# Last stage of a two-layer kernel: base rows loaded tile by tile, another order of gathers and of the fill

### Which function is being tuned?

```python
# x: (4, 512, 512); two layers, each added to x
x = x + ffn0(cond0(x, side, side, ...))   # router, top 2 of 16 experts, plus a shared expert
x = x + ffn1(cond1(x, side, side, ...))   # the last stage of the kernel
def ffn1(x):                              # on the mixed rows
    h = gelu(silu(bitlinear158(x, w1, b1)))   # 512 -> 2048, rms_norm, 8-bit rows, ternary weights
    return bitlinear158(layer_norm(h, ln_g, ln_b), w2, b2)   # 2048 -> 512
```

### Which lines change?

Base rows come in one load per tile; from tile 4 on a load waits until gather 1 of the tile four before has landed. Gather 0 runs three tiles ahead of gather 1, where it was four, and each step on POOL computes the pair's `rstd1` before its gathers, where it did so after them. VectorE clears the bias rows and makes the other constants. ACT's order in the steps before 0 is by tile.

```diff
-            FIRST, LAST = -LEAD - 6, NT + 2
+            FIRST, LAST = -LEAD - 5, NT + 2
-            loads = [(0, 1), (1, 2), (2, 4), (4, 8), (8, NT)]
@@ sync
-                def base(n):
-                    a, b = loads[n]
-                    sp.dma_start(x1[:, a:b], yshared[a:b].rearrange("t p c -> p t c")).then_inc(s[f"base_in{n}"], 16)
+                def base(t):
+                    if t >= RING:
+                        sp.wait_ge(s[f"gathered1{t % RING}"], 16 * (t // RING))
+                    sp.dma_start(x1[:, t], yshared[t]).then_inc(s[f"base_in{t % RING}"], 16)
...
-                base(2)
+                for t in range(2, RING):
+                    base(t)
                 sp.dma_start(lng_sb[:], lng.to_broadcast([P, INNER])).then_inc(s["rows_in"], 16)
                 sp.dma_start(lnb_sb[:], lnb.to_broadcast([P, INNER])).then_inc(s["rows_in"], 16)
-                base(3)
-                sp.wait_ge(s["gathered11"], 16)
-                base(4)
                 for t in range(FIRST, LAST + 1):
+                    if t + LEAD + 7 >= RING and there(t + LEAD + 7):
+                        base(t + LEAD + 7)
                     if there(t - 3):
                         store(t - 3)
@@ gpsimd
-                    for n, (a, _) in enumerate(loads):
-                        if t == a and k == 0:
-                            pool.wait_ge(s[f"base_in{n}"], 16)
+                    if k == 0:
+                        pool.wait_ge(s[f"base_in{t % RING}"], 16 * (t // RING + 1))
...
-                    if there(t + LEAD + 6):
-                        gather(t + LEAD + 6, 0)
-                    if there(t + LEAD + 2):
-                        gather(t + LEAD + 2, 1)
-                    if t == FIRST:
-                        pool.memset(braw[:], 0.0).then_inc(s["filled"], 1)
...
-                    g = t + LEAD - 1
                     if there(g) and g % 2:
...
                         pool.tensor_tensor(rstd1[:, v], ms1[:, v], half[:, v], ALU.pow).then_inc(s["rstd1"], 1)
+                    if there(t + LEAD + 5):
+                        gather(t + LEAD + 5, 0)
+                    if there(t + LEAD + 2):
+                        gather(t + LEAD + 2, 1)
                     if there(t):
                         add_b2(t)
@@ scalar, in step(t)
+                    if t < 0:
+                        quantised(t + 2)
+                        turned(t + 2)
+                        first_tanh(t + 1)
+                        squared(t + LEAD - 1)
+                        gated(t + LEAD)
+                    else:
+                        squared(t + LEAD - 1)
+                        quantised(t + 2)
...
@@ vector, in step(FIRST)
+                        dve.memset(braw[:], 0.0).then_inc(s["filled"], 1)
+                        dve.memset(f32(acols[:]), 0.0).then_inc(s["filled"], 1)
+                        dve.memset(half[:], -0.5).then_inc(s["filled"], 1)
+                        dve.tensor_copy(ident_h[:], ident[:]).then_inc(s["filled"], 1)
```

More of the change, by code:

```diff
@@ L1266, in step @@
                                            ALU.mult, ALU.mult).then_inc(s["beta"], 1)
-                    if there(t + LEAD + 6):
-                        gather(t + LEAD + 6, 0)
-                    if there(t + LEAD + 2):
-                        gather(t + LEAD + 2, 1)
-                    if t == FIRST:
-                        pool.memset(braw[:], 0.0).then_inc(s["filled"], 1)
[L1273 to L1276, removed]
+                    g = t + LEAD - 1
+                    if g == 1:
                         pool.wait_ge(s["filled"], 4)
-                    g = t + LEAD - 1
                     if there(g) and g % 2:
@@ L1297, in turned_half, with squared, quantised, gated @@
                     act.activation(hqT[:, t % 2, h * n:(h + 1) * n], ps_k[:], ACT.Copy, bias=-ROUND16).then_inc(s["hqT"], 1)
+                def squared(g):
+                    if there(g):
+                        act.wait_ge(s["z1"], 2 * g + 1)
+                        wait(act, s["sq1"], g)
+                        act.activation(junk1[:], z1[:, g % RING], ACT.Square, scale=0.5, accum_out=col(ssq, g)).then_inc(s["sq1"], 1)
+                def quantised(v):
+                    if there(v):
+                        act.wait_ge(s["stat"], STATS * group_of[v] + 2)
+                        wait(act, s["x_turned"], v)
+                        act.activation(xq[:], z1[:, v % RING], ACT.Copy, bias=ROUND16, scale=col(quant1, v)).then_inc(s["xq"], 1)
+                def gated(v):
+                    if there(v):
+                        act.wait_ge(s[f"gathered1{v % RING}"], 16 * (v // RING + 1))
+                        wait(act, s["z1"], 2 * v - 3)
+                        act.activation(sig[:, v % 2], x1[:, v], ACT.Tanh, scale=0.5).then_inc(s["sigx"], 1)
+                def first_tanh(v):
+                    if there(v):
+                        act.wait_ge(s["up_done"], v + 1)
+                        wait(act, s["hq"], v - 1)
+                        wait(act, s["sq"], v - 1)
+                        act.activation(hid5[:, v % 2], ps_i[:], ACT.Tanh, scale=col(halfalpha, v)).then_inc(s["tanh"], 1)
+                def turned(v):
+                    if there(v):
+                        act.wait_ge(s["x_turned"], v + 1)
+                        wait(act, s["up_done"], v - 1)
+                        act.activation(xqT[:, v % 2], ps_q, ACT.Copy, bias=-ROUND16).then_inc(s["xqT"], 1)
+                        act.activation(arow[:, v % 2], ps_a, ACT.Copy).then_inc(s["xqT"], 1)
                 def step(t):
@@ L1312, in step @@
                         act.activation(col(msv, t), col(vsum, t), ACT.Copy, bias=EPS, scale=1.0 / INNER).then_inc(s["mid"], 1)
[L1313 to L1338, removed]
+                    if t < 0:
[7 more added lines that the diff above has]
+                        quantised(t + 2)
+                        if there(t - 1):
+                            turned_half(t - 1, 0)
+                        gated(t + LEAD)
+                        first_tanh(t + 1)
+                        turned(t + 2)
```

### Where does the old version spend its time?

How to read it: one execution, slowest core, us unless ns; L and a number is a source line. 1 busy time by engine, 2 the same in 40 slices (tenths; PEclk the granted TensorE clock), 3 DMA queues, 4 the chain that set the end, 5 groups by cost and what they waited for, 6 DMA issues and landing times. The chain is left out here.

```text
span 1140.0 us, 15398 instructions
## 1 busy us (share of the span) xinstructions
PE 796.3 (70%) x3931; PEld 613.3 (54%) x3949; DVE 895.7 (79%) x924; ACT 524.6 (46%) x881; POOL 492.1 (43%) x382
## 2 busy tenths in 40 slices
PE   1019849778999489859849759889810567778875
PEld 1017537557676378748749658678710233444432
DVE  6999984987831189989989979999921489888895
ACT  3335533323111344453534525454211588888994
POOL 3864313413257442454272554463034565544342
PEclk9999879889999789988979869999965689888898
DMA  3328862420034735747645557464157434321122
GB/s 117 103 83 238 225 196 79 130 83 1 19 136 170 256 116 171 206 137 191 200 159 163 176 162 232 157 196 142 39 176 174 61 50 74 65 55 41 35 47 56
DMA packets 67898, 145.88 MB, mean 128 GB/s; under 512 B 7363, under 2 KB 7363, under 8 KB 67587
## 3 DMA queue, kind: packets, MB, share of 16 engines
q1 hardware_dynamic: 56262, 120.07, 33.1%
q0 software_dynamic: 11584, 25.19, 11.5%
HBM read 103.77 MB, written 45.65 MB: 131 GB/s over the span
## 5 line engine op out<-in xcount | busy, mean ns | idle before, releaser
L1115 PE MATMUL ps<-wuh,ah 128*128 x376 | 138.1, 367 | 71.5 <-POOL wul L860 68.2
L860 POOL TENSOR_TENSOR wul<-rawu,wuh 128x704 f32 (+1 forms) x64 | 116.4, 1847 | 126.1 <-ACT wuh L919 126.1
L1115 PE MATMUL ps<-wul,ah 128*128 x376 | 130.5, 347 | 0.0
L1115 PE MATMUL ps<-wuh,al 128*128 x376 | 130.2, 346 | 0.0
L1115 PEld LDWEIGHTS ps<-wuh,ah 128*128 128x128 f32 x376 | 78.6, 209 | 84.1 <-issue 84.0
L864 POOL TENSOR_TENSOR wdl<-rawd,wdh 128x512 f32 (+3 forms) x48 | 69.2, 1469 | 93.4 <-ACT wdh L927 93.4
L1243 POOL DMA_INDIRECT x<-yslots,slot x32 | 52.4, 1639 | 81.4 <-DMA x<-yshared 74.4
L663 PE MATMUL ps_u<-xh,s13h 128*128 128x512 f32 (+1 forms) x192 | 79.8, 415 | 0.0
L950 ACT ACTIVATE gatev<-ps 128x352 f32<-128x352 f32 x47 | 21.6, 460 | 125.8 <-PE ps L1115 57.2
L1115 PEld LDWEIGHTS ps<-wul,ah 128*128 128x128 f32 x376 | 78.8, 210 | 0.0
L1115 PEld LDWEIGHTS ps<-wuh,al 128*128 128x128 f32 x376 | 78.3, 208 | 0.0
(11 more groups left out here) (214 smaller groups left out, 2414.9 us busy)
## 6 DMA issues: line engine op xcount, KB each, us to landing
rawu<-w SPq DMA_DIRECT2D x64, 352.0 KB, 4.0
rows_in<-xrows SPq DMA_DIRECT2D x47, 256.5 KB, 3.5
yslots<-y_sb SPq DMA_DIRECT2D x47, 256.0 KB, 3.0
xrows<-zero SPq DMA_DIRECT2D x9, 1282.5 KB, 11.4
k_in<-kT SPq DMA_DIRECT2D x32, 256.0 KB, 3.4
raw<-wp SPq DMA_DIRECT2D x16, 512.0 KB, 5.9
rawd<-w SPq DMA_DIRECT2D x32, 256.0 KB, 4.1
piece<-wp SPq DMA_DIRECT2D x16, 512.0 KB, 5.5
```

The costliest lines, as they stand in the source:

```text
L860: pool.tensor_tensor(buffer(wul, n, j), rawu[:, j], f32(buffer(wuh, n, j)), ALU.subtract).then_inc(s["pool_lo"], 1)
L1115: last = pe.matmul(ps[:, p, 0:F], l_[:, p, c], r_, start=(c == 0 and k == 0), stop=(c == CK - 1 and k == 2))
```

### What were the times without the change?

| | |
|---|---|
| profiled execution | 1141.7 us, its span 1140.0 us |
| busy over the span | PE 70%, DVE 79%, ACT 46%, POOL 43% |
| stage begins (first instruction on DVE) | 834.83 us |
| DVE busy, 840 to 880 us | 5.36 us of 40 |
| DVE busy, 920 to 1110 us | 168.83 us of 190 |
| last normalisation (`hid`, DVE L1436), 16 times | from 909.0 to 1119.9 us |

### Faster or slower?

Change in run time: +0.42%.

The changed kernel takes 1147.93 us (median of 20 runs, 1142.49 to 1151.53), beside 1142.47 us (1137.43 to 1149.91) for the kernel before: a ratio of 1.0042, 95% interval 1.0026 to 1.0059, so 3.0 to 6.7 us slower. It lies inside the range that was forecast, on the other side of the time before.

A forecast was written before the change was run, and what follows sets the result against it. It took VectorE, about 14 us a tile behind the fill, as the bound, so only the first normalisations or later VectorE stalls move the end: 1142 - 4 (fill) + 2 (late store) = 1140 us, range 1130 to 1149.

The forecast's parts named there:

- the ring in the fill: Last stage's fill: base row t waits for gather 1 of tile t-4, gather 0 for that row; 10.2 us a turn.
- the late store: SyncE's queue: tile 0's store stands behind base row 15's load, would land near 979.5 us; costs up to 2.5 us.
- both terms of its sum: The fill's gain, entered as -4 us, and the late store's cost, entered as +2 us, on 1142 us.
- the first scales (`rstd1`) of the first two tiles come 10 us earlier: GpSimd in the fill: with the large base loads gone, first rstd1 near 878 us instead of 887.86 us.
- gather 1 of tile 0 was to land 16 us into the stage: Start of the ring in the fill: this gather should land near 851 us, base row 6 then near 874 us.
- the layer norm's scale (`rstd`) of tile 0 therefore comes hardly earlier: GpSimd's step 0, three turns further: rstd of tile 0 near 908 us, against 907.75 us before.
- Of the 10 us, 4 us are left: Fill: most of the 10 us is lost again; 4 us kept, since 5.2 us was measured under heavy transfers.
- The store of tile 0 waits and costs up to 2.5 us, entered as 2: SyncE's queue: base row 15's load waits for gather 1 of tile 11, landing near 976.3 us, ahead of this store.
- sooner than was read: VectorE in the later part: it was said to want tile 0's output buffer near 977 us.
- Behind the fill VectorE sets the pace: After the fill: VectorE, 89% busy, sets about 14 us a tile; only first normalisations or later stalls move the end.
- The rival of a ring that turns in 11 us or more: Fill under contention: rstd of tiles 0 and 1 4 to 6 us late, about 1150 us; no separate chance given.

### Why was the prediction wrong?

The changed kernel took 3.0 to 6.7 us more than the kernel before, by the interval. The main cause: on SyncE's queue the load of the last base row (tile 15) stands ahead of the store of tile 0 and waits for gather 1 of tile 11. The store left 29 us after its data was written (945.02 and 974.03 us), and VectorE waited 3.5 us for that output buffer, which tile 2 needs. With the store put ahead of the load the kernel took 1142.56 us, ratio 1.0008 (0.9992 to 1.0023) to the kernel before, and with only the first store held back in the kernel before it took 1146.37 us, ratio 1.0028 (1.0012 to 1.0044). The prediction was 1140 us, 2 us less than before. It had both mechanisms, the ring in the fill and the late store, but sized both terms of its sum wrongly, and so the sign came out wrong.

- The large base loads go, and the first scales (`rstd1`) of the first two tiles come 10 us earlier: right in kind. They came 7.7 us earlier, 45.4 us into the stage against 53.1. The ring started late: gather 1 of tile 0 was to land 16 us into the stage and landed at 19.1 us, because it took 8.2 us and not 5.2, beside the two 1 MB loads of the layer norm's rows.
- A ring (base load, gather 0, gather 1, and on to the base load four tiles later) takes 10.2 us a turn, and the layer norm's scale (`rstd`) of tile 0 therefore comes hardly earlier: right. A turn took 9.8 us, and `rstd` of tile 0 came 74.1 us into the stage against 73.0 before. At tile 4 both kernels stood at 129.3 us.
- Of the 10 us, 4 us are left, since a gather's 5.2 us to landing was measured under heavy transfers: this term failed, and its reason was a misreading. The 5.2 us is a median over 22 gathers of the kernel before, 16 of which had no large load beside them and took 4.5 to 5.6 us; the six that had one took 8.3 to 10.1 us. So there was nothing to win on that ground: in the ring of the changed kernel a gather took 5.0 us (median of 16), and the fill gave 0 us. With the store alone put ahead of the load, the stage took 305.0 us against 305.2 before.
- The store of tile 0 waits and costs up to 2.5 us, entered as 2: right in place, too small in size. The wait was 3.5 us in one trace and 3.4 us in another. The store took 3.4 us to free the buffer, right behind a load, where the same store with no load ahead took 2.2 us; and VectorE wanted the buffer at 973.9 us, 141.9 us into the stage, some 0.4 us sooner than was read.
- The sum should have been 0 and +3.5 instead of -4 and +2. The stage of the profiled execution grew by just that, 305.2 to 308.7 us.
- Behind the fill VectorE sets the pace, so a stall moves the end: right. After the wait every later `rstd` stood 3.5 us later (tile 5: 147.24 against 143.76 us into the stage), and so did the end.
- The rival of a ring that turns in 11 us or more, with about 1150 us: the time came near it, but not for its reason, as a turn took 9.8 us.

The ring is where the larger gain went. With the base load waiting for gather 0 of the tile four before instead of gather 1, the one edit took the kernel to 1117.85 us, ratio 0.9785 (0.9763 to 0.9806): six gathers followed each other 1.85 us apart where there had been two in 9.8 us, and `rstd` of tile 0 came at 50.1 us of the stage. In this kernel every tile has its own place in `x1`, and only the semaphore of a base row is shared, by every fourth tile. Gather 0 is the one instruction that waits for it, so it can be used again as soon as gather 0 of the old row has gone ahead, and waiting for gather 1 held the load back without need. 23.4 us of that gain are already there at tile 4 (129.3 against 105.9 us).

The page "DMA: Bandwidth & Descriptors" of the Trainium skill, section "Anatomy of one DMA — SWDGE (gpsimd) path", says that a wait on a semaphore is served by the engine that issues a transfer, before it hands the transfer on. This trace agrees: a store whose data was ready at 945 us left 0.36 us behind the load that it was queued after (973.67 and 974.03 us). The same section's fit for transfers that GpSimd issues, 2.0 us plus size over 436 GB/s, would give, as an estimate, 2.6 us for 256 KB. The plain base loads, which SyncE issues, landed in 2.7 us; the accumulating gathers of the same size, which GpSimd issues, took 5.0 us, so for them the measurement stands and not the fit.

What stays open: the medians differ by 5.5 and 5.0 us, the waits and the stage by 3.5 to 4.0 us. The intervals hold both, and no run told the rest apart from the spread between executions. Nor did a run separate the other parts of the new fill (GpSimd's scales ahead of its gathers, ScalarE's order, the constants on VectorE): only their sum together with the ring, 0 us, is shown.

### What carries over to other kernels?

When loads and stores share one in-order queue, look for the last load whose wait is met late: every store behind it is late too, and a double buffer then stalls its writer; put the store first, or give the load an earlier release. When a buffer or a semaphore is reused in a ring, follow the ring once round and add up its latencies, then ask which event really frees the slot: here one event earlier was worth 24.7 us. An earlier first result is worth nothing if the same engine must go through more turns of that ring before its next one that counts: here 7.7 us won at the first scales were gone at the first normalisation. Before a median is put into a sum, look at its shortest and longest: a median of 5.2 us stood for gathers of 4.5 us and of 10.1 us.

### What was not expected?

How long a gather of 256 KB takes to land showed only when the gathers were looked at one by one. Before the change, the six that were under way beside loads of 1 MB or more took 8.3 to 10.1 us to land, the other 16 took 4.5 to 5.6 us. In the changed kernel the first five, beside the two 1 MB loads of the layer norm's rows, took 6.7 to 10.0 us, and the 16 behind them 4.6 to 5.2 us. No run moved these two loads away from the gathers; as the ring starts with one of the five, that is an edit left to try.

Where gathers came back to back beside other base loads, with the base load waiting for gather 0, the median was 6.4 us (19 gathers from 826 to 900 us), and `rstd` of tile 0 still came 24 us earlier into the stage than in the changed kernel: several under way at once outweighed the longer time of each.
